# The first LayerNorm of a two-layer AdaLN block: mean by a TensorE product, and a new order for the set-up products

## Chip, core and metric

The kernel runs on one core of one Trainium2 chip. The metric is device time in microseconds, from one launch. Three runs of the kernel before took 748.51, 749.16 and 760.14 us; the median is 749.16.

## What is computed

Two transformer layers on x of shape (2, 1024, 128), in fp32. Each layer has six modulation vectors per batch row, made from a conditioning vector c:

```python
mod = (_silu(L0_c) @ L0_wmod).reshape(2, 6, 1, -1)
sa, ca, ga, sb, cb, gb = mod[:, 0], ..., mod[:, 5]
ga = (2 * (ga >= 0) - 1) * jnp.maximum(jnp.abs(ga), 0.25)     # gb likewise
h = _layernorm(x, axis=-1) * (1 + ca) + sa
x = x + ga * _L0_attn_ref(h, Wq, Wkv_down, Wk_up, Wv_up, Wout)
h = _layernorm(x, axis=-1) * (1 + cb) + sb
x = x + gb * _L0_ffn_ref(...)
```

Layer 0's attention has 16 heads of width 64 and is causal. Keys and values come from a latent of 32 columns, `latent = h @ Wkv_down`, `k = latent @ Wk_up`, `v = latent @ Wv_up`. Layer 0's second part is a small mixture of low-rank experts. Layer 1 has windowed attention (windows of 64, shifted by 32) and a routed feed-forward part of eight experts, run twice. Only the first norm and the way into layer 0's attention are touched here.

## The kernel before

**Layout.** Activations stand transposed, 128 features on the partitions and 2,048 tokens on the free axis, in four chunks of 512 (`NC` = 4, `CH` = 512; two chunks are one batch row). x comes in as rows, in four DMAs of 256 KB (L348), is turned by TensorE (L535) and copied out by ACT into `xT` (L985).

**Order.** Each engine runs one list of instructions written out by hand; there is no planner. Engines meet only at semaphores. SP alone issues the DMAs, in its program order. An engine whose next instruction waits does nothing behind it.

**Set-up of layer 0** (all ahead of the first score product):
- SP issues x chunk 0, the two c vectors, x chunk 1, both modulation weights `wmod` (384 KB each), x chunks 2 and 3, then `wqT`, `wkT`, `wvT`, `wo`, four copies of the down projection `wkv` (L360), and the small weights.
- DVE and ACT make silu(c). PE makes all twelve modulation vectors (L542), 2 columns each.
- The norm: PE makes the mean of a chunk with a constant matrix of 1/128 (L551), DVE subtracts it (L1264), ACT squares (L991), PE makes the variance (L558), ACT makes its inverse root by Ln and Exp (L995, L997), DVE multiplies by scale and root in one operation (L1288) and adds the shift (L1292). The result is `hT`.
- DVE copies the modulation vectors and limits the gates in 13 small operations (L1268 to L1279).
- Query-key product: PE multiplies each head's Wq by Wk_up (L570), which ACT copies to `qk` (L1001). With it, a query is `qk` applied to `hT` (L596); 4 heads make one group of 128 rows, so with two batch rows there are 8 groups. PE makes the latents (L581), four times over for the four heads of a group. Each query and latent is kept as an fp16 high part (ACT, L1012 and L1006) and a low rest (DVE or POOL).
- Latent rows `latO` (L605) and the product of value and output weights `vo` (L611), each copied by DVE (L1318, L1316).

**Bursts.** The softmax uses a row maximum taken ahead. A group's score maxima come in `NB` = 9 bursts: PE makes 4 heads' scores into the four PSUM banks called `quad` (L632, with a causal mask added by L636), DVE takes the maximum (L1327, L1332). The next burst needs the banks back. Ten bursts (`PRE`) run ahead of the main loop, with the later groups' queries (n = 2 to 15, `LATER_Q`) between them, two per burst, from the first burst on. After the ninth burst `turn_max` (L641) turns the group's row maxima, ACT negates them (L1059), and a DMA places them beside the queries.

**Main loop.** 96 steps, twelve for each group: transposed scores (L665), exponentials on ACT (L1034), causal masks and pair sums on POOL, values (L681) and row sums (L696) on PE, with the next group's bursts at set places (`SLOTS`, `EXTRA`). Each batch row's projection with `vo` and its addition to x with the gate come in the loop. PE's first `scores_t` follows its waits for all staged queries, `latO` and `vo`.

PSUM has eight banks: `bank[0]`, `bank[1]`, `bankY`, `bankM` and the four of `quad`.

Of the kernel before, what the change touches and what calls it, by code (L numbers as in the profile page):

```python
# [17 lines left out]
P = 128  # L18
# [6 lines left out]
GR = 4  # L25
# [4 lines left out]
UP = 64.0  # L30
NEG = -1e30
# [80 lines left out]
def later_q_of(k):  # L112
    return LATER_Q[2 * k:2 * k + 2]


def program(nc, a, out):
    with ExitStack() as ctx:
# [18 lines left out]
        mean_w = sb("mean_w", [P, P])  # L136
        epsc = sb("epsc", [P, 2])
# [41 lines left out]
        def sa(name, shape, dt=F32):  # L179
# [66 lines left out]
            "c_loaded", "w_attn_loaded", "ident_step", "consts", "csil_step", "silu_ready", "mod_product",  # L246
            "gate_step", "x_turned", "xT_ready", "qk_product", "qk_ready", "vo_product", "vo_ready", "lat_product",
# [27 lines left out]
        def norm_count(k, name, v):  # L275

            if k >= 3 and name in ("squared", "var", "ln", "rstd"):
                return NC * 3 + FFN_NORMS.index((k, v - 1)) + 1
            return NC * k + (2 if name == "h" and k == 3 else 0) + v
# [37 lines left out]
        def q_bank(n):  # L317

            return quad[n] if n < 2 else bank[n % 2][:]
# [26 lines left out]
        def _(sp):  # L346
            for c in range(NC):
# [4 lines left out]
                if c == 1:  # L352
                    sp.dma_start(wmod[:, 0, :], a["wmod0"]).then_inc(S["c_loaded"], 16)
                    sp.dma_start(wmod[:, 1, :], a["wmod1"]).then_inc(S["c_loaded"], 16)
            sp.dma_start(wqT, a["wqT"]).then_inc(S["w_attn_loaded"], 16)
            sp.dma_start(wkT, a["wkT"]).then_inc(S["w_attn_loaded"], 16)
            sp.dma_start(wvT, a["wvT"]).then_inc(S["w_attn_loaded"], 16)
            sp.dma_start(wo, a["wo"]).then_inc(S["w_attn_loaded"], 16)
            for r in range(GR):
                sp.dma_start(wkv[:, r, :], a["wkv"]).then_inc(S["w_attn_loaded"], 16)  # L360
# [34 lines left out]
        def _(pool):  # L395
# [3 lines left out]
                               pattern=[[-1, P]], channel_multiplier=1).then_inc(S["ident_step"], 1)  # L399
            pool.memset(mean_w[:], 1.0 / D).then_inc(S["ident_step"], 1)  # L400
# [126 lines left out]
        def _(pe):  # L527
# [3 lines left out]
            pe.wait_ge(S["ident_step"], 5)  # L531
            for c in range(NC):
                pe.wait_ge(x_loaded[c], 16)
                for i in range(4):
                    m = pe.transpose(quad[c][:, i * P:(i + 1) * P], x_rows[:, 4 * c + i, :], identf[:])  # L535
                m.then_inc(S["x_turned"], 1)

            pe.wait_ge(S["c_loaded"], 64)
            pe.wait_ge(S["silu_ready"], 1)
            for l in range(2):  # L540
                for j in range(6):
                    m = mm(bankM[:, (6 * l + j) * B:(6 * l + j + 1) * B], wmod[:, l, j * D:(j + 1) * D],  # L542
                           csil[:, 2, l * B:l * B + B], start=True, stop=True)
            m.then_inc(S["mod_product"], 1)
# [20 lines left out]

            norm(0, lambda e, c: e.wait_ge(S["xT_ready"], c + 1), True)

            pe.wait_ge(S["w_attn_loaded"], 16 * 8)
            for h in range(H0):
                m = mm(bank[0][:, h * C0:(h + 1) * C0], wqT[:, h, :], wkT[:, h, :], start=True, stop=True)  # L570
            m.then_inc(S["qk_product"], 1)

# [29 lines left out]
            for c in range(NC):  # L602
                latents(c)
            for i in range(NT):
                m = mm(bankY[:, i * C0:(i + 1) * C0], hT[:, i * P:(i + 1) * P], wkv[:, 0, :], start=True, stop=True)  # L605
            m.then_inc(S["latO_product"], 1)

            for g in range(H0 // GR):
                for j in range(GR):
                    h = GR * g + j  # L610
                    m = mm(bankM[C0 * j:C0 * j + C0, g * D:(g + 1) * D], wvT[:, h, :], wo[:, h, :],  # L611
                           start=True, stop=True)
            m.then_inc(S["vo_product"], 1)

            def burst(m):
# [4 lines left out]
                if m == 0:  # L620
                    pe.wait_ge(S["lat_hi"], NC)
                    pe.wait_ge(S["q_lo_ready"], 2)
                    pe.wait_ge(S["consts"], 7)
                else:
                    pe.wait_ge(S["max_taken"], m)
# [59 lines left out]
            def sums(pp):  # L685
# [5 lines left out]
                if kb == 0 and v > 0:  # L691
                    pe.wait_ge(S["ln_done"], v)
                if kb == 0 and c == 1 and 0 <= g - 2 < TAIL:
# [6 lines left out]
            for m in range(PRE):  # L700
                burst(m)
                for q in later_q_of(m):
                    queries(*q)
                if m == NB - 1:
                    turn_max(0)
                    pe.wait_ge(S["neg_max_ready"], 1)
            pe.wait_ge(S["q_staged"], 2 * NG - 2)
# [269 lines left out]
        def _(act):  # L977
            A = nc.scalar.activation
            act.preload_act_table_set("natural_log_exp_and_others")
            act.wait_ge(S["c_loaded"], 64)  # L980

            A(csil[:, 0, :], cT[:].rearrange("p l b -> p (l b)"), ACT.Exp, scale=-1.0).then_inc(S["csil_step"], 1)
            for c in range(NC):
                act.wait_ge(S["x_turned"], c + 1)
                A(xT[:, c * CH:(c + 1) * CH], quad[c], ACT.Copy).then_inc(S["xT_ready"], 1)  # L985
# [12 lines left out]

            norm(0, 0, True)
            act.wait_ge(S["qk_product"], 1)  # L1000
            A(qk[:], bank[0][:], ACT.Copy, scale=HD0 ** -0.5).then_inc(S["qk_ready"], 1)  # L1001
# [243 lines left out]
        def _(dve):  # L1245
# [20 lines left out]
            centre(0)  # L1266
            dve.wait_ge(S["mod_product"], 1)
            link(V.tensor_copy(mod[:].rearrange("p l j b -> p (l j b)"), bankM[:, 0:12 * B]))  # L1268

            for j in (1, 4):  # L1270
# [415 lines left out]
```

## Time and profile before

| what | value |
|---|---|
| median of 3 runs | 749.16 us |
| profiled execution, device time | 755.39 us |
| its span, first to last instruction | 753.7 us |
| PE busy | 646.2 us (86%) |
| PE weight loads | 256.6 us (34%) |
| DVE busy | 452.7 us (60%) |
| ACT busy | 458.2 us (61%) |
| POOL busy | 353.5 us (47%) |
| chain that ended last | PE 57%, DVE 19%, ACT 11%, issue 7%, POOL 4%, DMA 1% |
| mean granted TensorE clock | 0.944 |

Busy shares are means over the span; the set-up, the bursts, the main loop and layer 1 have different limits. An fp32 product is two passes (two rows' worth of instructions) in the trace, so a count of 24 is 12 products. Only the stretch up to about 100 us holds lines that the change touches, apart from a renumbering of semaphore counts. The profiled execution's span leaves 1.7 us outside it.

### The profile page before, as it was taken

To read this page: it belongs to the slowest core of one execution; us is meant where nothing else is said; L and a number is where in the kernel's file an instruction comes from. 1 tells how busy PE (TensorE), PEld (TensorE's weight loads), DVE (VectorE), ACT (ScalarE), POOL (GpSimd) and SP (SyncE) were. 2 spreads that over 40 slices of the span, in tenths; PEclk is the share of its full clock that TensorE was granted. 3 is DMA by queue.
4 is the path that set the end of the run, shared out by engine and by line. 5 is a ranking of instruction groups with operands and counts; after the bars stand their busy time and mean duration, and the time that the engine had idled before them with its cause. 6 is when DMAs were issued, how large, how long until landed. Compare 5 with 4: busy or idle time off the path is not lost.

```text
span 753.7 us, 11202 instructions
## 1 busy us (share of the span) xinstructions
PE 646.2 (86%) x4178; PEld 256.6 (34%) x4178; DVE 452.7 (60%) x540; ACT 458.2 (61%) x803; POOL 353.5 (47%) x358
## 2 busy tenths in 40 slices
PE   5997678889999999998887779986989798789996
PEld 4542122222222222222243335532434333343442
DVE  0547565666676667550055748875687477568674
ACT  1446365757576666668544636665775876775773
POOL 4017246777777776777810077500333233223343
PEclk9879599999999999999996979996999999999999
DMA  8011307000000000000020000000000000000000
GB/s 194 1 43 43 85 1 162 9 2 1 1 2 1 2 2 2 1 2 1 1 111 1 0 1 0 1 1 0 1 0 1 1 0 1 0 1 1 14 15 28
DMA packets 11969, 13.83 MB, mean 18 GB/s; under 512 B 3488, under 2 KB 8080, under 8 KB 11536
## 3 DMA queue, kind: packets, MB, share of 16 engines
q1 hardware_dynamic: 11920, 13.18, 7.2%
q8 instruction: 30, 0.49, 0.3%
q14 instruction: 19, 0.16, 0.1%
HBM read 5.77 MB, written 1.05 MB: 9 GB/s over the span
## 4 chain that ended last, share of the span: by engine, by line
PE 57%; DVE 19%; ACT 11%; issue 7%; POOL 4%; DMA 1%; SPq 0%; POOLq 0%; ACTq 0%; DVEq 0%
PE bankY L681 7%; PE stT L907 7%; PE bank L665 7%; PE bank L931 7%; ACT probs L1034 5%; DVE part_max L1332 5%; PE bankM L696 4%; DVE hid L1617 3%; PE stT L632 3%; PE stT L800 3%; PE stT L636 2%; DVE hidh L1622 2%; POOL hidh L523 2%; DVE row_max L1339 1%; PE bank L821 1%
## 5 line engine op out<-in xcount | busy, mean ns | idle before, releaser
L1332 DVE TENSOR_REDUCE part_max<-stT 128x4 f32<-128x2048 f32 (+2 forms) x80 | 147.8, 1864 | 84.1 <-PE stT L636 52.8
L523 POOL TENSOR_TENSOR hidh<-hid,hidh 128x1024 f16<-128x1024 f32 x32 | 76.0, 2376 | 184.0 <-ACT hidh L1204 184.0
L1034 ACT ACTIVATE probs<-bank 128x512 f32<-128x512 f32 (+2 forms) x256 | 112.1, 491 | 58.4 <-PE bank L665 55.2
L665 PE MATMUL bank<-q_st,lat 97*128 97x512 f16 (+3 forms) x384 | 106.0, 338 | 16.5 <-ACT probs L1034 7.9
L1617 DVE TENSOR_TENSOR hid<-bankY,hid 128x1024 f32<-128x1024 f32 x64 | 78.3, 1223 | 64.4 <-PE bankY L918 56.8
L931 PE MATMUL bank<-hidh,w2h 128*128 128x512 f16 x384 | 94.3, 382 | 19.2 <-DVE hidh L1622 10.5
L907 PE MATMUL stT<-xnh,w1h 128*128 128x512 f16 x384 | 95.1, 385 | 0.0
L1204 ACT ACTIVATE hidh<-hid 128x1024 f16<-128x1024 f32 x64 | 67.1, 1049 | 16.9 <-DVE hid L1617 16.6
L479 POOL TENSOR_TENSOR probs<-probs 128x768 f32<-128x768 f32 (+1 forms) x32 | 67.1, 2098 | 21.2 <-PE bankY L681 21.2
L1199 ACT ACTIVATE hid<-stT 128x1024 f32<-128x1024 f32 x64 | 65.0, 1016 | 17.8 <-PE stT L907 17.7
L665 PEld LDWEIGHTS bank<-q_st,lat 97*128 97x128 f16 x384 | 28.3, 97 | 120.4 <-ACT probs L1034 70.3
L479 POOL TENSOR_TENSOR hT<-hT,probs 128x1024 f32<-128x1024 f32 (+1 forms) x32 | 49.0, 1544 | 28.5 <-PE bankY L681 27.3
L681 PE MATMUL bankY<-probs,latO 128*32 128x512 f32 (+2 forms) x512 | 55.7, 507 | 5.2 <-POOL probs L466 5.1
L931 PEld LDWEIGHTS bank<-hidh,w2h 128*128 128x128 f16 x384 | 35.4, 98 | 69.9 <-DVE hidh L1622 18.7
L515 POOL TENSOR_TENSOR kx<-sq,head_of 128x512 f32<-128x512 f32 x32 | 34.0, 1084 | 49.7 <-ACT sq L1105 49.4
L907 PEld LDWEIGHTS stT<-xnh,w1h 128*128 128x128 f16 x384 | 38.1, 100 | 46.2 <-issue 3.2
L479 POOL TENSOR_TENSOR rstd<-rstd,probs 128x256 f32<-128x256 f32 (+1 forms) x32 | 40.3, 1270 | 12.8 <-PE bankY L681 11.6
L466 POOL TENSOR_SCALAR_AFFINE_SELECT probs<-probs 128x256 f32<-128x256 f32 x80 | 31.8, 413 | 26.3 <-ACT probs L1034 26.3
L1622 DVE TENSOR_TENSOR hidh<-hid,hidh 128x1024 f16<-128x1024 f32 x32 | 39.0, 1219 | 2.9 <-ACT hidh L1204 2.7
L1034 ACT ACTIVATE hT<-bank 128x512 f32<-128x512 f32 (+1 forms) x64 | 28.1, 494 | 20.0 <-PE bank L665 20.0
L1034 ACT ACTIVATE rstd<-bank 128x256 f32<-128x256 f32 (+1 forms) x64 | 28.2, 488 | 15.1 <-PE bank L665 14.5
L1327 DVE TENSOR_REDUCE part_max<-stT 128x8 f32<-128x2048 f32 x8 | 18.3, 2294 | 11.8 <-PE stT L636 11.8
(271 smaller groups left out, 950.9 us busy)
## 6 DMA issues: line engine op xcount, KB each, us to landing
q_st<-xc SPq DMA_DIRECT2D x8, 256.0 KB, 4.9
w<-in_w SPq DMA_DIRECT2D x2, 1024.0 KB, 5.9
x_rows<-in_x SPq DMA_DIRECT2D x4, 256.0 KB, 5.0
q_st<-q_hi SPq DMA_DIRECT2D x16, 64.0 KB, 2.0
q_st<-q_hi SPq DMA_DIRECT2D x8, 128.0 KB, 2.5
q_st<-sq SPq DMA_DIRECT2D x4, 256.0 KB, 5.2
out<-x_rows SPq DMA_DIRECT2D x4, 256.0 KB, 2.3
wmod<-in_wmod SPq DMA_DIRECT2D x2, 384.0 KB, 5.0
```

What stands on the lines that cost most here:

```text
L479: pool.tensor_tensor(a, a, b, ALU.add).then_inc(S["sums_ready"], 1)
L523: pool.tensor_tensor(hidh[:, u % HH, 1, :], hid[:, u % HB, :], hidh[:, u % HH, 0, :], ALU.subtract)\
L665: mm(bank[e % 2][:, 0:CH - q0], lat[0:97, bq * L + kb * P:bq * L + (kb + 1) * P], q_st[0:97, GR * g + j, c * CH + q0:(c + 1) * CH], start= ...
L681: m = mm(bankY[C0 * j:C0 * j + C0, q0:CH], latO[:, g // GR * QB + kb, :], probs_of(t)[:, j, 0:CH - q0], start=(kb == 0), stop=(kb == 4 * c ...
L907: m = mm(stT[:, u % 2, f * CH:(f + 1) * CH], w1h[:, wp, at:at + P], xnh[:, xp, cs], start=(t == 0), stop=(t == 2))
L931: m = mm(bank[q % 2][:], w2h[:, wp, at:at + P], hidh[:, u % HH, hp, f * CH:(f + 1) * CH], start=(e == 0 and n == 0), stop=(e == E1 - 1 and ...
L1034: A(probs_of(t)[:, j, 0:width], bank[e % 2][:, 0:width], ACT.Exp).then_inc(S["exp_done"], 1)
L1199: A(hid[:, u % HB, :], stT[:, u % 2, :], ACT.Silu, scale=1.0 / UP).then_inc(E["act"], 1)
L1204: A(hidh[:, u % HH, 0, :], hid[:, u % HB, :], ACT.Copy).then_inc(E["hid_hi"], 1)
L1332: last = V.tensor_reduce(part_max[:, :, u:u + 1], heads_max[:, :, at:at + width], AX.X, ALU.max)
L1617: V.tensor_tensor(h2, bankY[:].unsqueeze(1).broadcast_to([P, 2, CH]), h2, ALU.mult)\
L1622: V.tensor_tensor(hidh[:, u % HH, 1, :], hid[:, u % HB, :], hidh[:, u % HH, 0, :], ALU.subtract)\
```

## The change

The first norm no longer uses the shared norm routine. PE multiplies each chunk by a constant matrix, the identity less 1/128 (`centre_w`, made by POOL), so that the mean is gone in the product; ACT squares it straight from PSUM, and DVE takes it from PSUM in the scale-and-root operation. DVE's four subtractions are gone. The order on PE is written out: 16 warm-up products of the identity, chunks 0 and 1 turned and centred, chunks 2 and 3 turned, two modulation vectors (shift and scale of the first norm), two variances, two more centrings, the query-key product, two more variances. ACT's and DVE's orders follow. Only the first two modulation vectors load and are made at first; the other ten (the gates and layer 1) load behind the attention weights, are made by PE after the tenth burst (`gate_products`), and copied and limited by DVE in step 1 of the main loop (`gates`), 14 small operations. The `wkv` copies load ahead of `wvT` and `wo`. Latents 2 and 3 come after the first burst; later queries start one burst later; latent rows and output weights (`latent_rows`, `value_weights`) come after the eighth burst and its queries; DVE copies them after the ninth maximum.

```diff
+WARM = 16
 def later_q_of(k):
-    return LATER_Q[2 * k:2 * k + 2]
+    return LATER_Q[2 * k:2 * k + 2] if k >= 0 else []
...
-            return quad[n] if n < 2 else bank[n % 2][:]
+            return quad[2 + n] if n < 2 else bank[n % 2][:]
+        centred = [bank[0][:], bank[1][:], bankY[:], quad[0]]
...
# SP
                 if c == 1:
-                    sp.dma_start(wmod[:, 0, :], a["wmod0"]).then_inc(S["c_loaded"], 16)
-                    sp.dma_start(wmod[:, 1, :], a["wmod1"]).then_inc(S["c_loaded"], 16)
-            sp.dma_start(wqT, a["wqT"]).then_inc(S["w_attn_loaded"], 16)
-            sp.dma_start(wkT, a["wkT"]).then_inc(S["w_attn_loaded"], 16)
+                    sp.dma_start(wmod[:, 0, 0:2 * D], a["wmod0"][:, 0:2 * D]).then_inc(S["shift_loaded"], 16)
+            sp.dma_start(wqT, a["wqT"]).then_inc(S["qk_loaded"], 16)
+            sp.dma_start(wkT, a["wkT"]).then_inc(S["qk_loaded"], 16)
+            for r in range(GR):
+                sp.dma_start(wkv[:, r, :], a["wkv"]).then_inc(S["qk_loaded"], 16)
             sp.dma_start(wvT, a["wvT"]).then_inc(S["w_attn_loaded"], 16)
             sp.dma_start(wo, a["wo"]).then_inc(S["w_attn_loaded"], 16)
-            for r in range(GR):
-                sp.dma_start(wkv[:, r, :], a["wkv"]).then_inc(S["w_attn_loaded"], 16)
+            sp.dma_start(wmod[:, 0, 2 * D:6 * D], a["wmod0"][:, 2 * D:6 * D]).then_inc(S["gate_loaded"], 16)
+            sp.dma_start(wmod[:, 1, :], a["wmod1"]).then_inc(S["gate_loaded"], 16)
...
# POOL, behind the identity
+            pool.memset(centre_w[:], -1.0 / D).then_inc(S["centre_w"], 1)
+            pool.wait_ge(S["centre_w"], 1)
+            pool.affine_select(out=centre_w[:], in_=centre_w[:], compare_op=ALU.not_equal, fill=1.0 - 1.0 / D, base=0,
+                               pattern=[[-1, P]], channel_multiplier=1).then_inc(S["centre_w"], 1)
...
# PE
+            pe.wait_ge(S["ident_step"], 2)
+            for i in range(WARM):
+                mm(bank[1][:, 0:P], identf[:], identf[:], start=True, stop=True)
+            def turn_in(c):
+                pe.wait_ge(x_loaded[c], 16)
+                if c >= 2:
+                    pe.wait_ge(S["xT_ready"], c - 1)
+                for i in range(4):
+                    m = pe.transpose(quad[c % 2][:, i * P:(i + 1) * P], x_rows[:, 4 * c + i, :], identf[:])
+                m.then_inc(S["x_turned"], 1)
+            def centre_in(c):
+                pe.wait_ge(S["xT_ready"], c + 1)
+                mm(centred[c], centre_w[:], xT[:, c * CH:(c + 1) * CH], start=True, stop=True).then_inc(N["centred"], 1)
+            def var_in(c):
+                pe.wait_ge(N["squared"], c + 1)
+                if c >= 2:
+                    pe.wait_ge(N["ln"], c - 1)
+                mm(quad[2 + c % 2], mean_w[:], sq[:, c * CH:(c + 1) * CH], start=True, stop=True).then_inc(N["var"], 1)
+            turn_in(0)
+            turn_in(1)
+            pe.wait_ge(S["centre_w"], 2)
+            centre_in(0)
+            centre_in(1)
+            turn_in(2)
+            turn_in(3)
+            pe.wait_ge(S["shift_loaded"], 16)
+            pe.wait_ge(S["silu_ready"], 1)
+            modulations(0, 2).then_inc(S["shift_product"], 1)
+            pe.wait_ge(S["ident_step"], 5)
+            var_in(0)
+            var_in(1)
+            centre_in(2)
+            centre_in(3)
+            pe.wait_ge(S["qk_loaded"], 16 * 6)
+            for h in range(H0):
+                m = mm(quad[1][:, h * C0:(h + 1) * C0], wqT[:, h, :], wkT[:, h, :], start=True, stop=True)
+            m.then_inc(S["qk_product"], 1)
+            var_in(2)
+            var_in(3)
...
             queries(0, 1)
-            for c in range(NC):
-                latents(c)
-            for i in range(NT):
-                m = mm(bankY[:, i * C0:(i + 1) * C0], hT[:, i * P:(i + 1) * P], wkv[:, 0, :], start=True, stop=True)
-            m.then_inc(S["latO_product"], 1)
...
+            latents(0)
+            latents(1)
+            def latent_rows():
+                pe.wait_ge(N["h"], norm_count(0, "h", NC))
...
+            def value_weights():
+                pe.wait_ge(S["w_attn_loaded"], 32)
...
+            def gate_products():
+                pe.wait_ge(S["gate_loaded"], 32)
+                pe.wait_ge(S["vo_ready"], 1)
+                modulations(2, 12).then_inc(S["mod_product"], 1)
...
             for m in range(PRE):
                 burst(m)
-                for q in later_q_of(m):
+                if m == 0:
+                    latents(2)
+                    latents(3)
+                for q in later_q_of(m - 1):
                     queries(*q)
+                if m == NB - 2:
+                    latent_rows()
+                    value_weights()
                 if m == NB - 1:
                     turn_max(0)
                     pe.wait_ge(S["neg_max_ready"], 1)
+            gate_products()
...
# ACT
+            copy_in(0)
+            copy_in(1)
+            square_in(0)
+            square_in(1)
+            copy_in(2)
+            copy_in(3)
+            act.wait_ge(S["ident_step"], 5)
+            inv_root_in(0)
+            inv_root_in(1)
+            square_in(2)
+            square_in(3)
+            act.wait_ge(S["qk_product"], 1)
+            A(qk[:], quad[1], ACT.Copy, scale=HD0 ** -0.5).then_inc(S["qk_ready"], 1)
+            inv_root_in(2)
+            inv_root_in(3)
...
# DVE
+                V.scalar_tensor_tensor(out=xc[:, cs], in0=centred[c], scalar=mod[:, 0, 1, c // 2:c // 2 + 1],
+                                       in1=rstd[:, cs], op0=ALU.mult, op1=ALU.mult).then_inc(N["scaled"], 1)
...
+            def gates():
+                dve.wait_ge(S["mod_product"], 1)
+                V.tensor_copy(modf[:, 2 * B:12 * B], bankM[:, 2 * B:12 * B]).then_inc(S["gates_moved"], 1)
...
             for m in range(PRE):
                 take(m)
+                if m == 0:
+                    latents(2)
+                    latents(3)
+                if m == NB - 1:
+                    copy_weights()
             for t in range(STEPS):
+                if t == 1:
+                    gates()
```

## Rows read from the trace of the kernel before

**Rows 1.** Chain of waits, first 60 us: start, length (us), what.
```profile
4.29 8.33 DMA x_rows<-in_x
...
29.31 5.56 PE bank L570 x32
...
44.54 3.49 PE bankY L605 x32
48.03 1.86 PE bankM L611 x32
49.89 0.55 PE stT L632 x4
```
**Rows 2.** Timeline, first 13 us: start, length, engine, line, operation, count [idle before].
```profile
1.24 0.29 POOL L398 TENSOR_SCALAR_AFFINE_SELECT identf<-identf 128x128 f32<-128x128 f32 x1 [0.23 <-POOL identf L396]
...
7.59 2.41 SPq L360 DMA_DIRECT2D wkv<-in_wkv  x4
...
10.90 1.12 PE L535 MATMUL stT<-identf,x_rows 128*128 128x128 f32 x4 [4.46 <-DMA x_rows<-in_x]
```
**Rows 3.** Timeline of the bursts: second and eighth maximum, row maximum, first scores.
```profile
54.75 2.29 DVE L1332 TENSOR_REDUCE part_max<-stT 128x4 f32<-128x2048 f32 x1 [1.30 <-PE stT L632]
...
73.30 2.29 DVE L1332 TENSOR_REDUCE part_max<-stT 128x4 f32<-128x2048 f32 x1 [0.82 <-PE stT L636]
...
79.66 0.19 DVE L1339 TENSOR_TENSOR row_max<-part_max 128x32 f32<-128x32 f32 x1
...
82.55 1.01 PE L665 MATMUL bank<-q_st,lat 97*128 97x512 f16 x2 [1.28 <-DMA q_st<-neg_max]
```
**Rows 4.** Timeline of the main loop's first group: a maximum and the burst after it.
```profile
88.63 2.29 DVE L1332 TENSOR_REDUCE part_max<-stT 128x4 f32<-128x2048 f32 x1 [0.72 <-PE stT L632]
...
91.45 0.61 PE L632 MATMUL stT<-lat_hi,q_hi 32*128 32x128 f16 x8
...
92.77 2.36 DVE L1332 TENSOR_REDUCE part_max<-stT 128x4 f32<-128x512 f32 x2 [1.85 <-PE stT L636]
```
**Rows 5.** Timeline, products by number of passes: modulation, means twice, two later queries.
```profile
13.58 5.12 PE L542 MATMUL bankM<-csil,wmod 128*128 128x2 f32 x24
...
18.56 3.76 PE L551 MATMUL stT<-xT,mean_w 128*128 128x512 f32 x4
...
25.68 1.02 PE L551 MATMUL stT<-xT,mean_w 128*128 128x512 f32 x2
...
57.42 1.98 PE L596 MATMUL bank<-hT,qk 128*128 128x512 f32 x4
```
**Rows 6.** Stretches: length, busy PE, PEld, DVE, ACT, POOL, PEclk, DMA share, GB/s.
```profile
31.00:32.00 1.00, 1.00 (x7) 1.00 (x6) 0.96 (x3) 0.00 (x0) 0.00 (x0) 0.50 0.00 0
41.00:42.00 1.00, 0.97 (x3) 0.14 (x1) 0.30 (x1) 0.93 (x2) 0.00 (x0) 0.96 0.00 0
76.00:80.00 4.00, 1.32 (x13) 0.86 (x9) 2.55 (x3) 0.00 (x0) 0.00 (x0) 0.50 0.00 0
92.00:94.00 2.00, 1.84 (x24) 0.94 (x20) 1.23 (x2) 0.62 (x3) 2.00 (x4) 0.93 0.02 4
```
**Rows 7.** Groups by line and form: count | busy us, mean ns | idle before.
```profile
L1288 DVE SCALAR_TENSOR_TENSOR xc<-xc,mod,rstd 128x512 f32<-128x512 f32 x4 | 3.0, 748 | 0.0
L995 ACT ACTIVATE rstd<-stT,epsc 128x512 f32<-128x512 f32 x4 | 2.7, 678 | 0.5 <-PE stT L558 0.5
L1346 DVE SCALAR_TENSOR_TENSOR xT<-bankM,mod,xT 128x512 f32<-128x512 f32 x6 | 4.5, 751 | 29.4 <-PE bankM L650 29.3
```
**Rows 8.** Timeline, DVE's copies of output weights and latent rows.
```profile
49.96 0.69 DVE L1316 COPY vo<-bankM 128x512 f32<-128x512 f32 x1 [4.06 <-PE bankM L611]
...
50.57 0.68 DVE L1318 COPY latO<-bankY 128x512 f32<-128x512 f32 x1
```
**Rows 9.** Timeline, first and last of the 13 small modulation operations on DVE.
```profile
27.35 0.17 DVE L1268 COPY mod<-bankM 128x24 f32<-128x24 f32 x1
...
29.79 0.16 DVE L1279 TENSOR_TENSOR mod<-mod,sgn 128x4 f32<-128x4 f32 x1
```
**Rows 10.** DMA issues: count, KB each, median us from issue to landing.
```profile
wkv<-in_wkv SPq DMA_DIRECT2D x4, 16.0 KB, 8.6
```

## The prediction before the run

> **What bounds the kernel now.** I read the chain of waits first, up to the first score product. It shows a serial start: until 49.89 us nothing overlaps the set-up, and that instant, the first burst of scores, is where all later work begins [rows 1]. The reader sees there the late x chunks (8.33 us), the query-key product (5.56), latent rows (3.49) and output weights (1.86), each on the path. The timeline then says why the inputs are late: the third x chunk is turned at 10.90, behind 768 KB of modulation weights [rows 2]. From the first burst to 79.66 the order is strict: burst on PE, 2.29 us maximum on DVE, next burst, because all bursts share one PSUM area; the scores loop starts at 82.55 [rows 3]. Its first group still alternates with DVE [rows 4]; later groups the change doesn't touch. So the change is worth what it moves 82.55 and the first group, no more.
>
> **The clock.** The same product took 1.88 us at 18.56 (3.76 for two) and 1.02 at 25.68 [rows 5]: the two levels, 1.2 and 2.4 GHz. By these durations the start ran at the lower level and rose near 23.9, behind a run of wide products, though the record prints no lower level that early. The granted clock is 0.50 at 31 to 32, after narrow products began at 29.31, stays low until about 41, is low again at 76 to 80, after a thin stretch, and recovers at 92 to 94 [rows 1, 6]. So I cost each product at both levels.
>
> **The start, part by part** (W is the end of the warm-up). *Warm-up:* 16 products of 128 columns are 32 passes of 0.213 us (5.12 for 24 passes with as wide a weight load) [rows 5]. They begin when the identity is ready, 1.53 [rows 2], and end at 8.4 if all run low, at 5.0 if all run high. I take W = 7.6, near the low end, since the wide products from 18.56 on ran low for most of their first stretch. x's first half has landed by then; before, turning it early gained nothing, since the rest waited for the second half. *x and modulation:* 640 KB fewer lie ahead of x's second half; at the old rate (1.54 MB from 0.8 to 10.90) 0.90 and 1.15 MB have come by 6.7 and 8.4, before PE asks at W+3.0.
>
> High clock: a 512-column product costs 0.85 us and the last of a run a tail of 0.3 (1.98 for two, four passes; at the low clock 1.7 each, 3.76 for two) [rows 5]; ACT takes 0.6 to 0.7 an operation and DVE's combined scale and product 0.75 [rows 7]; reading PSUM instead of SBUF in that product costs nothing (0.751 against 0.748) [rows 7]. Turn 0 and the copy: W+1.3. Two centring products: W+3.2. Turns 2 and 3: W+4.1 (half of 1.12 each [rows 2]). Two shift/scale products: W+4.5. Variances 0, 1: W+6.3. Centring 2, 3: W+7.8. Query-key: 32 passes at about 0.11 (latent rows, 3.49 for 32 [rows 1]) are 3.5 high; 5.56 as measured when the clock fell in the middle. Variances 2, 3: 1.7 or 3.4. Last Ln and its wait: 0.9, which `queries` need for their bank. Two queries and two latents: 3.4 or 6.8. Copy to fp16: 0.9. All high that is W+18.9 = 26.5; high up to query-key and low after it W+25 = 32.6. I take 30.0, query-key as measured, the variances and one query low and the rest high, because before the low level outlasted query-key and gave way during the latents [rows 1, 6]. Below, the subtraction's four DVE operations and POOL's two centring-matrix steps (0.5 us, done by 2.3) are hidden: DVE waits for PE all through, and the last POOL constant is wanted only at the first burst. First burst: 30.0 - 49.8 = **-19.8** (bounds -23.3 and -17.2).
>
> **The bursts.** Latents 2 and 3 follow the first burst. Their 1.7 us hide beside the 2.29 maximum at the high clock, but DVE's two residuals (1.4 us) precede the second maximum: it starts 4.5 us after the first burst, against 4.9 before [rows 3]; slow, 5.6. *Queries* shift by one burst, so the eighth (index 7) has two, and behind them come latent rows and output weights, all ahead of the ninth burst in PE's order: 1.75 + 3.49 + 1.86 = 7.1, of which the maximum covers 2.3 [rows 1, 3, 5]. That is **+5.0** (bounds +4.4 and +7.6 with the clock low in part). So the two products leave one serial stretch for another. SP's order is unchanged in the query placements; its gate loads move behind the attention weights and are wanted 60 us later; wvT and wo too.
>
> **The turn into the loop.** Before, row maximum to scores was 82.55 - 79.66 - 0.19 = 2.7, the negated maximum's round trip [rows 3]. Now DVE copies latent rows and weights after the row maximum (0.68 + 0.69 [rows 8]), PE waits for that copy, since it overwrites the same bank, and then makes 10 modulation products, 20 passes x 0.213 = 4.3, with the scores behind them. 1.4 + 0.15 + 4.3 - 2.7 = **+3.2**, low clock assumed as at 76 to 80 [rows 6]; +1.0 at the 0.11 a pass that latent rows had [rows 1]. DVE's tenth maximum waits 1.4 longer beneath these products, at no cost.
>
> By the Trainium skill (TensorE: Matmul & The Clock Gate, LDWEIGHTS) a load of 128 weight columns takes 128/1.2 = 107 ns, whatever the clock; the product term would be 2.1 and the turn +1.0 us, an estimate. The traced 0.213 us at the low level [rows 5] speaks against it for fp32, the 0.11 at the high level [rows 1] agrees, and the sum keeps 4.3.
>
> *Gates:* 14 small operations, against 13 in 2.6 us before (27.35 to 29.95) [rows 9], now stand between two maxima of the first group: 2.8. Idle time before the next maximum is 1.85 but PE's next burst waits for the delayed one: 88.63 + 2.1 + 2.29 = 93.0 instead of 91.45, so **+1.6** [rows 4]. Nothing at all, if the exponentials are the later path, bounds it below; 2.8 above.
>
> **Sum:** -19.8 + 5.0 + 3.2 + 1.6 = -10.0 us. The profiled execution took 755.39 (span 753.7), so 745.4 by that; it lies 6.2 above the median of the three runs, 749.16, and the difference carries over: **739**.
>
> **Rivals.**
> 1. *The clock holds from the warm-up on.* For it: dense centring and variance work; against it: narrow query-key passes lowered it before [rows 1, 6]. -23.3 + 4.4 + 1.0 + 1.6 = -16.3: 733.
> 2. *Slower: the warm-up doesn't lift the clock, and the start runs low.* For it: 5 us of modulation passes and turns before 18.56 did not lift it [rows 5]; against it: warm-up passes are 128 wide, not 2, without a gap. With W = 8.4 and every product doubled the first burst comes at 41.5, -8.3; bursts +7.6, turn +3.2, gates +1.6: +4.1, 753. It decides from a first burst later than 49.8 - 9.8 = 40.0.
> 3. *Query-key waits for its weights.* The four copies of the down projection now gate it, and took 8.6 us each from issue to landing, the last issued near 9.4 [rows 2, 10]. If they land as before, at 18.0, instead of the 13 that 1.85 MB at the old rate suggest, the product starts 2.6 after W+7.8 = 15.4: 742. The Trainium skill (DMA: Bandwidth & Descriptors, Specifications) says rows under 512 B miss line rate; these are 128 B. By that rule it is this rival; no row isolates it.
>
> **Numbers.** Forecast 0.58 (own range 734 to 745), rival 1 0.18, rival 2 0.12, rival 3 0.08, 0.04 for something else. The range leaves out the outer part of rivals 1 and 2 and allows for runs of one kernel lying 748.51 to 760.14 apart: 732 to 748. Two per cent, about what this kernel's measurement can tell from none, is 15 us, 734.2 to 764.1: rival 1 and the forecast's lower edge give faster 0.21, rival 2's upper edge slower 0.04.
>
> **What would show it.** First burst at 30 (right: 26 to 33; wrong: 40). Centring products at 0.85 us near 9: the warm-up works; at 1.7, it doesn't. A gap of about 7 us between the eighth and ninth burst; DVE idle some 5 us there. Twenty modulation passes of 0.21 us ahead of the first scores, and those about 6 us behind the row maximum. Two adjacent maxima of the first group 2.8 us further apart, with small operations between. From the second group on, the same spacing as before. Wrong is the sum if PE hides the latent rows beside DVE, or if the loop's later groups change their length.

## The result, and the profile after

The changed kernel takes 747.35 us (median of 20 runs, 744.07 to 748.66); the kernel before took 751.71 in the 20 runs beside it (747.69 to 760.14). The ratio is 0.9932, 95% interval 0.9907 to 0.9956: a gain of 4.4 us by the medians, 5.1 by the ratio, where 10 were forecast. The time lies in the stated range of 732 to 748, and the interval separates the gain from none, but the gain is under half of the one forecast and under 2 per cent. The profiled execution took 744.98 us, its span 743.3.

Yet between the two profiled executions the span fell by 10.4 us (753.7 to 743.3), close to the forecast's sum. So the questions are two: where the 10.4 come from, and why the medians show only 4.4.

The timeline of the kernel after, PE in the start (start, length in us, engine, line, operation, number of passes, idle time before and who ended it):

```profile
1.58 6.56 PE L542 MATMUL bank<-identf 128*128 128x128 f32 x32 [1.58 <-POOL identf L403]
...
7.98 1.04 PE L549 MATMUL stT<-identf,x_rows 128*128 128x128 f32 x8
...
9.36 1.96 PE L554 MATMUL bank<-xT,centre_w 128*128 128x512 f32 x4 [0.34 <-ACT xT L1043]
...
16.00 3.75 PE L585 MATMUL stT<-wk_wv,wq_wo 64*128 64x32 f32 x32
...
22.87 1.96 PE L633 MATMUL stT<-hT,qk 128*128 128x512 f32 x4 [1.20 <-issue]
...
27.38 0.40 PE L680 MATMUL stT<-lat_hi,q_hi 32*128 32x512 f16 x4 [0.83 <-ACT lat_hi L1088]
```

The warm-up's 32 passes take 0.205 us each, near the low level's 0.213 [rows 5]. Behind them every product up to the first burst runs at the high level: two centrings take 1.96 us, the query-key product 3.75 where it had taken 5.56 [rows 1]. The first burst stands at 27.38 instead of 49.83.

The same timeline from the second maximum to the first scores, DVE and PE:

```profile
31.68 2.29 DVE L1428 TENSOR_REDUCE part_max<-stT 128x4 f32<-128x2048 f32 x1
...
51.80 3.87 PE L645 MATMUL bankY<-wkv,hT 128*128 128x32 f32 x32
55.60 1.93 PE L653 MATMUL bankM<-wq_wo,wk_wv 64*32 64x128 f32 x32
...
59.08 2.36 DVE L1428 TENSOR_REDUCE part_max<-stT 128x4 f32<-128x512 f32 x2 [6.55 <-PE stT L684]
61.47 0.19 DVE L1435 TENSOR_TENSOR row_max<-part_max 128x32 f32<-128x32 f32 x1
...
62.18 0.68 DVE L1413 COPY vo<-bankM 128x512 f32<-128x512 f32 x1
...
63.01 4.43 PE L564 MATMUL bankM<-csil,wmod 128*128 128x2 f32 x20
...
67.30 1.01 PE L713 MATMUL bank<-q_st,lat 97*128 97x512 f16 x2
```

The second maximum starts 4.3 us behind the first burst (forecast 4.5). Latent rows and output weights now hold the ninth burst, and DVE waits 6.55 us. Behind the row maximum the 20 modulation passes take 4.43 us and the first scores follow after 5.83 us instead of 2.89 [rows 3].

The first group of the main loop, DVE and then PE's next burst:

```profile
72.56 0.17 DVE L1363 COPY mod<-bankM 128x20 f32<-128x20 f32 x1
...
75.38 0.16 DVE L1374 TENSOR_TENSOR mod<-mod,sgn 128x4 f32<-128x4 f32 x1
75.58 2.29 DVE L1428 TENSOR_REDUCE part_max<-stT 128x4 f32<-128x2048 f32 x1
...
77.92 0.61 PE L680 MATMUL stT<-lat_hi,q_hi 32*128 32x128 f16 x8 [1.66 <-DVE part_max L1428]
```

The gate operations take 3.0 us ahead of the maximum at 75.58, and PE's burst, 8.90 us behind the first scores before [rows 3, 4], comes 10.62 behind them: 1.7 late, as forecast. What was not forecast stands in the stretches between the milestones (length, busy time of PE, PEld, DVE, ACT and POOL with counts, granted clock, DMA share, GB/s). First the kernel after, cut at the first burst, the row maximum, the first scores and the second row maximum:

```profile
0.00:27.38 27.38, 23.42 (x109) 16.46 (x110) 8.48 (x17) 14.22 (x25) 8.94 (x32) 1.00 0.59 135
27.38:61.47 34.09, 26.82 (x176) 13.63 (x176) 22.68 (x14) 16.88 (x33) 15.88 (x14) 0.91 0.19 47
61.47:67.30 5.83, 5.22 (x25) 4.50 (x26) 3.68 (x4) 0.27 (x1) 0.00 (x0) 0.50 0.46 102
67.30:102.29 34.99, 30.28 (x185) 8.12 (x185) 20.92 (x25) 17.41 (x38) 13.69 (x15) 0.64 0.13 30
102.29:743.30 641.01, 560.83 (x3717) 215.87 (x3717) 395.56 (x481) 409.04 (x708) 315.69 (x300) 0.96 0.04 11
```

And two such stretches of the profiled kernel before, the start and the first group:

```profile
0.00:49.83 49.83, 38.66 (x166) 25.32 (x167) 14.19 (x34) 16.95 (x29) 8.48 (x30) 0.88 0.39 89
82.55:112.54 29.99, 24.81 (x184) 6.92 (x184) 19.55 (x12) 17.41 (x38) 13.61 (x15) 0.84 0.24 54
```

The first group lasts 34.99 us instead of 29.99, at a mean clock of 0.64 instead of 0.84, with the same PE work save one (185 passes against 184). 1.7 to 2.0 of the 5.0 are the late maximum; the other 3 go with the lower clock, at which nearly the same passes keep PE busy for 30.28 us instead of 24.81. From the second row maximum on the two executions are equally long: 641.0 against 641.2.

### The profile page after: what moved, and what is told of

The parts are those of the page before. It is cut to its first block, busy times and chain, and to the rows that moved or that the text cites. A ratio compares the mean times of both kernels' runs of the same rounds, so it can differ in the third digit from the quotient of the medians.

```text
span 743.3 us, 11274 instructions
## 1 busy us (share of the span) xinstructions
PE 646.6 (87%) x4210; PEld 258.6 (35%) x4210; DVE 451.3 (61%) x539; ACT 457.8 (62%) x803; POOL 354.2 (48%) x360
## 4 chain that ended last, share of the span: by engine, by line
PE 57%; DVE 20%; ACT 11%; issue 7%; POOL 4%; POOLq 0%; ACTq 0%; DVEq 0%
PE stT L964 7%; PE bankY L729 7%; PE bank L713 7%; PE bank L988 7%; ACT probs L1116 5%; DVE part_max L1428 5%; PE bankM L746 4%; DVE hid L1720 3%; PE stT L680 3%; PE stT L857 3%; PE stT L684 2%; DVE hidh L1725 2%; POOL hidh L532 2%; DVE row_max L1435 1%; ACT hidh L1286 1%
## 5 line engine op out<-in xcount | busy, mean ns | idle before, releaser
L713 PE MATMUL bank<-q_st,lat 97*128 97x512 f16 (+3 forms) x384 | 108.0, 344 | 15.1 <-ACT probs L1116 7.7
L488 POOL TENSOR_TENSOR hT<-hT,probs 128x1024 f32<-128x1024 f32 (+1 forms) x32 | 49.0, 1543 | 30.4 <-PE bankY L729 29.2
L729 PE MATMUL bankY<-probs,latO 128*32 128x512 f32 (+2 forms) x512 | 57.2, 520 | 4.9 <-POOL probs L475 4.9
L475 POOL TENSOR_SCALAR_AFFINE_SELECT probs<-probs 128x256 f32<-128x256 f32 x80 | 31.9, 415 | 33.5 <-ACT probs L1116 33.4
```

The costliest lines, as they stand in the source:

```text
L488: pool.tensor_tensor(a, a, b, ALU.add).then_inc(S["sums_ready"], 1)
L713: mm(bank[e % 2][:, 0:CH - q0], lat[0:97, bq * L + kb * P:bq * L + (kb + 1) * P], q_st[0:97, GR * g + j, c * CH + q0:(c + 1) * CH], start= ...
L729: m = mm(bankY[C0 * j:C0 * j + C0, q0:CH], latO[:, g // GR * QB + kb, :], probs_of(t)[:, j, 0:CH - q0], start=(kb == 0), stop=(kb == 4 * c ...
```

## Experiments

**The kernel before, traced three more times.** Nothing edited.

> The kernel before, unchanged, traced a second time. Theory A: the 755.39 us of the execution behind the prediction is an upper one of a spread (20 runs, 747.69 to 760.14) that the clock makes between the start and the loop's first group. An execution near 749 then has its first score product at 76 to 80 us instead of 82.55, or its first group shorter by 3 to 6 us, and from the second group on the same spacing; the granted clock rises earlier or falls later than in the trace known. Theory B: the spread comes from layer 1 or the loop's later groups; the first scores then stand at 82 to 83 us in any execution, and 5 us or more are made behind 300 us.

> The kernel before, unchanged, traced a third time, to have both ends of its spread. Theory A: near 755 us the first score product is at 82 to 83 us and the first group ends (second row maximum) near 112.5; near 749 one of the two is 4 to 7 us earlier. Theory B: both agree within 1 us whatever the total.

> The kernel before once more, traced. The three traces so far (755, 757, 759 us) have a mean clock of 0.941 to 0.944; executions near 747 to 749 have 0.951. Theory A: with 0.951 the low stretches between the start and the second row maximum, or those between 400 and 540 us, are shorter by 10 us or more in sum, and the trace says which. Theory B: the mean clock is a result of another delay, and the low stretches are the same in place and length.

Measured: 757.4, 759.23 and 748.93 us. The first burst stood at 48.01, 50.17 and 44.00 us, the first row maximum at 77.84, 79.85 and 73.05, against 49.83 and 79.66 in the trace behind the prediction [rows 3]. The trace of the fourth, PE's query-key product, queries, first burst, and DVE's row maximum:

```profile
27.34 3.76 PE L570 MATMUL bank<-wk_wv,wq_wo 64*128 64x32 f32 x32
31.78 3.42 PE L596 MATMUL stT<-hT,qk 128*128 128x512 f32 x4 [0.69 <-ACT qk L1001]
...
44.00 0.40 PE L632 MATMUL stT<-lat_hi,q_hi 32*128 32x512 f16 x4
...
73.05 0.19 DVE L1339 TENSOR_TENSOR row_max<-part_max 128x32 f32<-128x32 f32 x1
```

Its stretches, cut at the same milestones:

```profile
0.00:44.00 44.00, 33.69 (x164) 22.04 (x165) 14.32 (x34) 16.79 (x29) 8.48 (x30) 0.96 0.42 99
44.00:73.05 29.05, 19.48 (x112) 7.72 (x108) 21.96 (x14) 14.45 (x28) 15.86 (x14) 0.93 0.13 32
73.05:75.94 2.89, 1.01 (x5) 0.24 (x6) 1.41 (x2) 0.27 (x1) 0.00 (x0) 0.50 0.02 3
75.94:106.05 30.11, 24.93 (x184) 7.03 (x184) 19.54 (x12) 17.41 (x38) 13.61 (x15) 0.83 0.24 53
106.05:747.20 641.15, 561.02 (x3717) 215.99 (x3717) 395.57 (x481) 409.00 (x708) 315.55 (x300) 0.96 0.04 11
```

The same program reaches its first burst at 44.00 instead of 49.83, at a mean clock of 0.96 instead of 0.88. PE's rows in the two traces give the parts: the query-key product saves 1.85 us (3.76 against 5.61 by its timeline row), the latents, the output weights and a first query 2.2 together, a variance 0.9, all through the clock; the third x chunk, turned at 10.05 instead of 10.90, the other 0.85. The rest is as long as in the trace behind the prediction (641.15 against 641.16 us). Theory A holds for these two executions. It does not hold for the whole spread. The second trace reaches its first scores 1.8 us earlier than the one behind the prediction (80.75 against 82.55) and is still 2.0 longer, and the third, with nearly the same start, is 3.8 longer (757.5 against 753.7). Both lose it behind the second row maximum, where they take 645.0 and 644.9 us instead of 641.2, so a part of theory B is true. The changed kernel does the same: its second trace (the run `after_again`, 747.01 us) takes 644.4 us there and the first 641.0. The two stretches, of the kernel before and of the changed one:

```profile
112.61:757.50 644.89, 564.28 (x3717) 216.78 (x3717) 395.66 (x481) 409.17 (x708) 315.93 (x300) 0.96 0.04 11
```

```profile
100.86:745.30 644.44, 564.28 (x3717) 216.93 (x3717) 395.63 (x481) 409.16 (x708) 315.48 (x300) 0.95 0.04 11
```

The same 3,717 passes keep PE busy for 564.3 us instead of 560.1 to 561.0, so this part, too, goes with TensorE's clock; why an execution gets one length or the other is not shown.

**Gate operations out of the first group.** The copy stays in step 1, the 13 others move on:

```diff
+            def limits():
                 for l, j in ((0, 4), (1, 1), (1, 4)):
...
                 if t == 1:
                     gates()
+                if t == 22:
+                    limits()
```

> The changed kernel, but of the 14 small gate operations only the copy stays in step 1 of the main loop; the 13 others stand in step 22. Theory A: they delayed a maximum by 2.7 us, which left PE waiting 1.66 us at the third step's burst and held the clock low for the rest of the first group; without them the group's first bursts come 2 us earlier and the clock rises some 10 us earlier: 3 to 5 us faster than the changed kernel, 742 to 744. Theory B: only the delay itself counts, 1 to 2 us: 745 to 746. Theory C: the first group is bound by ACT and PE: no change, 747.

Measured: 750.83 us (10 runs, 748.39 to 752.52; ratio 0.9964, interval 0.9928 to 1.0). By the times that is slower than the changed kernel, which no theory had; the two were not run side by side, and the intervals of their ratios overlap (0.9907 to 0.9956 for the changed kernel). The trace shows two things. The first group, from 69.13 to the second row maximum at 99.00, is back at its old length and clock:

```profile
69.13:99.00 29.87, 24.70 (x185) 6.80 (x185) 18.56 (x12) 17.41 (x38) 13.62 (x15) 0.84 0.15 35
```

So the 13 operations cost the first group 5.1 us (34.99 - 29.87), not their own 2.8: theory A, there. In the other traces that have them in step 1 the group lasts 33.5 to 34.2 us, so 3.6 to 5.1 is the range. But in step 22 they cost more. From DVE's and POOL's timelines:

```profile
136.47 1.51 DVE L1437 TENSOR_TENSOR row_max<-part_max 128x32 f32<-128x32 f32 x1
...
147.79 1.82 POOL L488 TENSOR_TENSOR rstd<-rstd,probs 128x768 f32<-128x768 f32 x1
...
147.88 1.75 DVE L1371 TENSOR_SCALAR sgn<-mod 128x4 f32<-128x4 f32 x1
...
153.07 2.29 DVE L1430 TENSOR_REDUCE part_max<-stT 128x4 f32<-128x2048 f32 x1
...
181.00 1.52 DVE L1437 TENSOR_TENSOR row_max<-part_max 128x32 f32<-128x32 f32 x1
```

An operation on 4 columns that takes 0.17 us alone [rows 9] took 1.75 beside POOL's addition; all 13 took from 146.11 to 153.03, 6.9 us, and the fourth row maximum came 44.5 us behind the third where the other traces have 35.9 to 37.5. The Trainium skill (SBUF — State Buffer, Terms) says that DVE and GpSimd share one pair of SBUF ports by an exclusive lock held for a whole instruction; the two rows agree, 1.75 us beside 1.82, with the ends 0.02 us apart.

**Gate products and operations into gaps.** PE makes two modulation vectors behind each of bursts 3 to 7; DVE limits them ahead of the ninth maximum:

```diff
+                if 2 <= m <= 6:
+                    if m == 2:
+                        pe.wait_ge(S["gate_loaded"], 32)
+                    last = modulations(2 * m - 2, 2 * m)
...
-            gate_products()
...
+                if m == NB - 2:
+                    gates()
                 if m == NB - 1:
                     copy_weights()
             for t in range(STEPS):
-                if t == 1:
-                    gates()
```

> The changed kernel, but PE makes the ten later modulation vectors two at a time behind the third to seventh burst, and DVE copies and limits them ahead of the ninth maximum, where it stood idle for 6.55 us. Theory A: the first scores come 2.9 us earlier behind the row maximum (2.7 instead of 5.8), the two maxima of the first group 2 us closer, and the clock's low stretch shorter: 5 to 8 us faster than the changed kernel, 739 to 742. Theory B, where the clock has no part: 4.5 to 5 us, 742 to 743. Theory C: the small products push the bursts apart by as much as they cost at the turn, and nothing is won, 746 to 747.

> The later modulation vectors behind the bursts and their limits in DVE's gap, once more with more rounds. Theory A: the turn's 2.9 us and the first group's 5 to 6 us are won back in full, 6 to 9 us under the changed kernel of this job. Theory B: the earlier four runs were lucky ones: 3 to 5 us.

Measured: 740.07 us (4 runs) and 741.19 (6 runs, ratio 0.9829, interval 0.9773 to 0.9886), with the changed kernel at 746.95 in the second set. The timeline of the first, row maximum and first scores, and below it the first group's stretch:

```profile
61.53 0.19 DVE L1436 TENSOR_TENSOR row_max<-part_max 128x32 f32<-128x32 f32 x1
...
64.44 1.01 PE L709 MATMUL bank<-q_st,lat 97*128 97x512 f16 x2 [1.30 <-DMA q_st<-neg_max]
```

```profile
64.44:96.22 31.78, 26.92 (x184) 7.54 (x184) 19.52 (x11) 17.52 (x38) 13.62 (x15) 0.77 0.23 51
```

The row maximum stands where it stood (61.53 against 61.47), so the products are hidden in the bursts; the turn is 2.91 us again instead of 5.83, and the group 31.78 instead of 34.99: 2.9 + 3.2 = 6.1, and the medians differ by 5.8 in the set they share. Theory A holds in mechanism: against the changed kernel's 747.35 the first run lies 7.3 lower, within its 5 to 8, though from another set, and the second's 5.8 is just under its 6 to 9. The group is not back at the 29.87 that it has with the operations in step 22: its clock is 0.77, not 0.84, with no small operation in it, so the operations are not all that sets the clock there; what else does stays open.

**Latent rows first.**

```diff
+            latent_rows()
+            value_weights()
             for m in range(PRE):
                 burst(m)
...
-                if m == NB - 2:
-                    latent_rows()
-                    value_weights()
```

> The changed kernel with latent rows and output weights back ahead of the first burst, as before the change; their copies on DVE stay where the change puts them. Theory A: the move behind the eighth burst only changed which stretch waits for them. The first burst comes 5 to 6 us later (32 to 34), the gap ahead of the ninth burst shrinks from 6.5 to about 2 us of DVE idle time, the row maximum stands within 1.5 us of 61.5, and the time within 2 us of the changed kernel. Theory B: their place under the eighth maximum hides them, and this kernel is 4 to 5 us slower.

Measured: 745.20 us (4 runs, 742.85 to 748.7). PE's two products and first burst:

```profile
28.40 3.65 PE L645 MATMUL bankY<-wkv,hT 128*128 128x32 f32 x32
31.99 1.08 PE L653 MATMUL bankM<-wq_wo,wk_wv 64*32 64x128 f32 x32
33.00 0.40 PE L680 MATMUL stT<-lat_hi,q_hi 32*128 32x512 f16 x4
```

The first burst is 5.6 us later, DVE's wait ahead of the ninth maximum 1.04 instead of 6.55, the row maximum at 62.60, 1.1 later; at the second row maximum (102.50 against 102.29) nothing is left of it. Theory A: that move bought nothing. Part of the 5.6 is the slower of two starts that the next experiment shows: here, too, the two queries took 3.75 us instead of 1.96.

**No warm-up.** `WARM = 0`.

> The changed kernel without the 16 warm-up products. Theory A, the forecast's: the warm-up lifts the clock that turns, centring, variances and queries run at. Without it x is turned from 3.7 us on, but at the lower level; the first burst comes at 33 to 38 us instead of 27.4, and the whole is 5 to 9 us slower than the changed kernel (752 to 756). Theory B: waiting for the warm-up's end costs as much as the clock gives; the first burst comes within 2 us of 27.4 and the time is 745 to 749.

Measured: 746.14 us (4 runs, 743.2 to 749.04), the changed kernel's time. PE in its start:

```profile
3.75 1.09 PE L549 MATMUL stT<-identf,x_rows 128*128 128x128 f32 x4 [3.75 <-DMA x_rows<-in_x]
...
6.16 3.57 PE L554 MATMUL bank<-xT,centre_w 128*128 128x512 f32 x4
...
15.44 3.76 PE L585 MATMUL stT<-wk_wv,wq_wo 64*128 64x32 f32 x32
19.13 3.16 PE L560 MATMUL stT<-sq,mean_w 128*128 128x512 f32 x4
23.11 3.70 PE L633 MATMUL stT<-hT,qk 128*128 128x512 f32 x4 [0.82 <-issue]
```

x is turned at 3.75 instead of 7.98; the first centrings are slow, and still the query-key product starts 0.6 us earlier. The clock then fell behind that product (3.16 and 3.70 us where 1.98 and 1.96 stood with warm-up), and the first burst came at 29.36, 2.0 later; 0.3 of that is left at the second row maximum (102.58). But these 2.0 are not the warm-up's: five traces have this start with warm-up, and the first burst stands at 27.3 to 27.4 in three and at 29.6 to 29.7 in two (the gate operations in step 22, and the second run with the gaps). PE in the first of these two:

```profile
19.46 2.79 PE L560 MATMUL stT<-sq,mean_w 128*128 128x512 f32 x4
23.08 3.75 PE L633 MATMUL stT<-hT,qk 128*128 128x512 f32 x4 [0.82 <-issue]
...
29.69 0.40 PE L680 MATMUL stT<-lat_hi,q_hi 32*128 32x512 f16 x4 [0.83 <-ACT lat_hi L1088]
```

The clock fell behind the query-key product there as it did without warm-up. Theory B: the start's high clock was not the warm-up's doing alone, and the wait for its end eats what it gives.

**Everything spread.** From the kernel with the gaps: output weights behind the last variance, a quarter of the latent rows behind the eighth burst and the rest behind the ninth, the 13 gate operations on POOL.

```diff
             var_in(3)
+            value_weights()
...
-                    latent_rows()
-                    value_weights()
+                    latent_rows(0, 4)
+                if m == NB - 1:
+                    latent_rows(4, NT)
...
# POOL, behind its last query rest
+            limits()
```

> The kernel gates_gap with three further moves: output weights behind the last variance product of the first norm, where PE waits for ACT; latent rows one quarter behind the eighth and three quarters behind the ninth burst, beside those maxima; the 13 gate operations on POOL behind its last query rest. Theory A: DVE's wait of 6.5 us ahead of the ninth maximum falls to about 2 us; the row maximum comes 3.5 to 5 us earlier (57 to 58), nothing is given back, and the kernel takes 734 to 737 against 740 of gates_gap. Theory B: the first group is bound by its own products, and the stretch gained there is lost again to a lower clock: 738 to 741.

> Output weights early, latent rows beside the last two maxima, gate limits on POOL. Theory A: 4 us under the kernel gates_gap, the 4.7 us by which its row maximum stood earlier in the trace. Theory B: later stretches of the trace, which lie on another phase of the clock, take half of it back: 1 to 2.5 us.

> The same without the warm-up products. Theory A: with the first group no longer held back, the 1.8 us by which the first burst comes later without them reach the end: 1 to 3 us slower than with them. Theory B: the warm-up is worth nothing here either, within 1 us, since x is turned 4 us earlier without it and the clock rises during the first centring products.

> The changed kernel, unchanged, beside the other three on one chip. Theory A (the sum of the traces so far: start -16.6 to -22.4, bursts +4.3 to +5.0, turn +2.9, first group +4.9 against the kernel before): 745 to 748, 4 to 7 us under the kernel before, whichever of its starts prevails.

Measured: 738.14 us (6 runs) and 737.81 (6 runs, ratio 0.9791, interval 0.9734 to 0.9847); without the warm-up 733.06 (6 runs, 730.91 to 736.37, ratio 0.9739, interval 0.9683 to 0.9794); the changed kernel in the same set 746.95 (12 runs, ratio 0.9938, interval 0.9909 to 0.9967). In the spread kernel the wait ahead of the ninth maximum is 1.09 us and the row maximum at 56.79, 4.7 us earlier than in the kernel with the gaps, as theory A said, though its 738.14 us lie above that theory's 734 to 737. In the set they share the medians differ by 3.4 (741.19 to 737.81), between the two theories of the second run: behind the second row maximum its traces take 644.7 and 644.8 us. That is not the spread kernel's own: it is the longer of the two lengths that the kernel before and the changed one have as well, and the trace of the kernel with the gaps in the shared set had the shorter, 641.2. The changed kernel's 746.95 bears out its expectation. Without the warm-up the spread kernel's start is shorter still, which neither theory expected; PE there, and DVE's row maximum:

```profile
6.22 2.52 PE L575 MATMUL bank<-xT,centre_w 128*128 128x512 f32 x4
...
26.64 0.40 PE L701 MATMUL stT<-lat_hi,q_hi 32*128 32x512 f16 x4 [0.83 <-ACT lat_hi L1116]
...
55.35 0.19 DVE L1452 TENSOR_TENSOR row_max<-part_max 128x32 f32<-128x32 f32 x1
```

The first burst is at 26.64, against 28.07 with it, so 1.4 us are seen there. The 4.7 between the medians are not the warm-up's price: without it three of the six runs took 730.9 to 731.1 us and three 735.0 to 736.4; with it one of twelve took 731.9 and the others 737.3 to 738.8. Lower group against lower the difference is about 1 us, upper against upper about 2, and that the lower group came up more often in six runs may be chance. This version is the fastest: 18.4 us under the kernel before (751.50 in its set), 14 under the changed one (746.95).

## Why the prediction was wrong

The terms of the sum, in us, beside the traces:

| step | forecast | against the trace behind the prediction | against the fourth trace |
|---|---|---|---|
| first burst | -19.8 | -22.4 | -16.6 |
| bursts | +5.0 | +4.3 | +5.0 |
| turn into the loop | +3.2 | +2.9 | +2.9 |
| first group (gates) | +1.6 | +5.0 | +4.9 |
| sum | -10.0 | -10.2 | -3.8 |

**The step that failed first** is in the sum: "it lies 6.2 above the median of the three runs, 749.16, and the difference carries over". It doesn't. 2.5 of the 6.2 were only the median of three runs lying under that of twenty (751.71). And the execution behind the prediction lay high because its start ran long: against the fourth trace 5.8 of 6.5 us lie in the start, 4.9 of them through the clock (0.88 in the mean), and the new start removes just that. An execution of the same kernel near 749 begins its bursts 5.8 us earlier, and against it the start term is 16.6, not 19.8 or 22.4. I costed every product of the new start at both clock levels and the old start at one, the one that the trace happened to have. The runs shown reached from 748.51 to 760.14, 11.6 us, more than the forecast gain; that was the hint. This also answers the second question: 755.39 is 3.68 above the median of the twenty runs before, 744.98 is 2.37 below the median of those after, and 10.41 - 3.68 - 2.37 is the 4.36 between the medians. The 2.37 do not come from the start: the second trace of the changed kernel, at the median's 747.0, reaches its second row maximum 1.4 earlier than the first and takes 3.4 longer behind it.

**The second** is "+1.6" for the gates, with 2.8 as its upper bound. The late maximum delayed PE's burst by 1.7, as worked out, but the group lasted 5.0 longer (4.2 in the second trace), and with the 13 operations in step 22 it had its old length: they cost 3.6 to 5.1 there. The bound priced the delay alone and left out the clock: 0.64 in the mean over that group, 0.84 with them gone. That the clock takes the other 3 us is read from the two stretches, not from a run that holds the clock and moves only the operations.

**Right** were the bursts (the 7 us of products ahead of the ninth, cover 2.3), the turn at the low clock (20 passes of 0.22 us, 4.43 in sum), the start's order and, in mechanism, the whole chain; the rest of the kernel kept its length in the profiled pair. By the Trainium skill (TensorE: Matmul & The Clock Gate, LDWEIGHTS) 128 weight columns load in 107 ns, which would have made those passes 2.1 us, an estimate; the traced 4.43 decide against it at the low clock. The warm-up ended near 8.0 us, where 7.6 was taken (6.6 to 8.0 over five traces). The first burst at 27.4 is nearer to the first rival's 26.5, the clock held; in two further traces of the same start, at 29.6 and 29.7, the clock fell behind query-key and the forecast's 30.0 is met. With the warm-up both occurred, so the mechanism that the rivals turned on decides little. Query-key did not wait for its weights: its row shows no idle time before it (16.00, where the centring from 15.05 lasts 1.02).

Some of the prediction's own additions do not come out: the listed parts of the new start give 25.8 all high and 30.9 with the low level behind query-key, not 26.5 and 32.6, and about 30.4 for the case chosen, not 30.0; 7.1 - 2.3 is 4.8, not 5.0. Corrected, they move the sum by 0.2 us.

That the sum agrees between the profiled executions, 10.2 against 10.0, is luck: the start term came out 2.6 better and the bursts 0.7, the first group 3.4 worse. The agreement would have passed as proof had only those two been compared.

## What to carry to other kernels

Take the execution that a sum starts from for one draw: when the runs spread by more than the gain, trace the kernel before several times and size each removed stretch against each; trace the kernel after more than once, too. Moving work off the first critical stretch helped here only where another engine was busy in the place it went to: behind the eighth burst 7 us of products had 2.3 us of cover, while ten modulation vectors behind five bursts left the row maximum where it was (61.53 against 61.47). A chain of small operations of 2.8 us, between two steps in which PE and DVE wait for each other, cost 3.6 to 5.1 us.

## What the runs showed of the hardware beyond this

A small DVE operation was stretched tenfold by a neighbour: 0.17 us alone, 1.75 us while POOL ran a 128x768 addition of 1.82 us. TensorE's clock in the start of one unchanged program differed between executions enough to move the first burst by 5.8 us (44.00 and 49.83), with the query-key product at 3.76 or 5.61 us by the timeline; 4.9 of the 5.8 went through the clock. The stretch behind the second row maximum took 641.0 to 641.2 us in four of the fourteen traces and 644.4 to 645.0 in eight, both lengths in the kernel before and in the changed one; the other two are 642.8 (no warm-up) and 651.7 (gate operations in step 22).
